# Causal attention with an exact row maximum: the maxima's rows are brought under Q by two DMAs over DRAM in place of four transposes and a copy

### What is the reference?

```
x  = attention input, 4096 tokens x 512, float32; 16 heads of 32
xn = layernorm(x)
q, k, v = split(xn @ w_qkv.T + b_qkv);  q, k = rope(q), rope(k)
scores = q k^T / sqrt(32), causal;  attn = softmax(scores) v
mlp = rmsnorm(silu(gate) * up) @ ternary(w_proj).T    # gate, up = split(x @ ternary(w_gate_up).T)
out = x + attn + mlp
```

### What does the change do?

The two parts of a group's maxima are stored by one DMA to a small DRAM tensor, four bytes at a time (2 rows x 4 blocks x 128 partitions), and loaded by a second DMA as two rows of 512 floats to their place under Q^T. ScalarE issues both: the store seven quads before the group begins, the load four quads before it, after waiting for the store to have landed. TensorE waits for the load ahead of the group's first scores. The transposes, the copies, and the waits that kept them apart from the folds in their shared PSUM bank are gone. The maxima run 16 quads ahead in place of 14, so two groups and not one are ready before the first scores.

```diff
--- before.py
+++ after.py
@@ -47,6 +47,7 @@
 QGROUP = 64
 GU_COLS = 2 * HT * KT * P
 DMA = 16
+MROWS = 2
 MASKED = -1.0e30
 SCALE = 1.0 / float(np.sqrt(np.float32(HD)))
 LN_EPS = 1e-5
@@ -64,6 +65,7 @@
         qk=dram("qk_split", [2, 2, HEADS // 8, 2, P, T], F32),
         v=dram("v_tokens", [NT, P, D], F32),
         y=dram("y_heads", [HEADS, P, NT, HD], F32),
+        nm=dram("max_rows", [HEADS * NG, MROWS, G], F32),
     )
 
 
@@ -823,14 +825,14 @@
     QUADS = NG * (NG + 1) // 2
     RUN = HEADS * QUADS
     MAXES = TPG * QUADS
-    LEAD = 14
+    LEAD = 16
+    STORE_LEAD, LOAD_LEAD = 7, 4
     AHEAD = LEAD * TPG
     RING = 10
     GROUPS = 4
     BANKS = 3
     FOLD_LAG = 3
     ROWS = 3 * HD
-    MROWS = 2
     LOADS = 13 * DMA
 
     quads = [(h, k, g, q) for h in range(HEADS) for k, g in enumerate(ORDER) for q in range(g + 1)]
@@ -893,13 +895,10 @@
 
         return NG * quads[n][0] + quads[n][1]
 
-    rows_at, limit = {}, RUN
-    for n in sorted(ended, reverse=True):
-        at = min(limit - 1, begins[ended[n]] - 3)
-        while at in fold_after or at in turn_in or at - 1 in turn_in:
-            at -= 1
-        assert at >= n + 2
-        rows_at[at], limit = ended[n], at
+    store_at, load_at = {}, {}
+    for n, kk in ended.items():
+        assert n + 2 <= begins[kk] - STORE_LEAD
+        store_at[begins[kk] - STORE_LEAD], load_at[begins[kk] - LOAD_LEAD] = kk, kk
 
     ctx = ExitStack()
     with ctx:
@@ -914,7 +913,7 @@
         pt = [sb(f"p{b}", [P, TPG, G], F32) for b in range(RING)]
         pmax = [sb(f"pmax{b}", [P, TPG, NG], F32) for b in range(2)]
         gmax = [sb(f"gmax{b}", [P, TPG], F32) for b in range(GROUPS)]
-        nm = [sb(f"nm{b}", [P, TPG, MROWS], F32R) for b in range(GROUPS)]
+        nm = [sb(f"nm{b}", [P, MROWS, TPG], F32R) for b in range(GROUPS)]
         acc = [sb(f"acc{b}", [P, 2, G], F32) for b in range(GROUPS)]
         ot = [sb(f"ot{b}", [P, G], F32) for b in range(GROUPS)]
         folds = sb("folds", [P, 2 * P], F32)
@@ -933,7 +932,9 @@
         out_stored = [sem(f"out_stored{b}") for b in range(2)]
         mx_ready, mx_read = sem("mx_ready"), sem("mx_read")
         gmax_ready = sem("gmax_ready")
-        nm_ready, nmt_ready, qrow_ready = sem("nm_ready"), sem("nmt_ready"), sem("qrow_ready")
+        nm_ready = sem("nm_ready")
+        row_stored = [sem(f"row_stored{b}") for b in range(GROUPS)]
+        row_loaded = [sem(f"row_loaded{b}") for b in range(GROUPS)]
         st_ready, p_ready = sem("st_ready"), sem("p_ready")
         pv_done = sem("pv_done")
         sum_done = sem("sum_done")
@@ -999,20 +1000,13 @@
                                      start=False, stop=True)
                 last.then_inc(mx_ready, 1)
 
-            def turn_maxima(kk):
-
-                pe.wait_ge(nm_ready, kk + 1)
-                for t in range(TPG):
-                    last = pe.transpose(misc[0:MROWS, t * P:(t + 1) * P], nm[kk % GROUPS][:, t, :].bitcast(F32),
-                                        K["ident"][:, :])
-                last.then_inc(nmt_ready, 1)
-
             def scores(n, j):
 
                 h, _, g, q = quads[n]
                 m, b = TPG * n + j, h % 2
                 if j == 0 and q == 0:
-                    pe.wait_ge(qrow_ready, group(n) + 1)
+                    kk = group(n)
+                    pe.wait_ge(row_loaded[kk % GROUPS], DMA * (kk // GROUPS + 1))
                 if m >= BANKS:
                     pe.wait_ge(p_ready, m - BANKS + 1)
                 kb, w, bank = TPG * q + j, width(n, j), st[m % BANKS]
@@ -1080,20 +1074,11 @@
                 last.then_inc(turn_done, 1)
 
             pe.wait_ge(ones_set, 2)
-            waiting = []
             for p in range(AHEAD):
                 max_chunk(p)
-                if p in ends:
-                    waiting.append((p + BANKS + 1, ends[p]))
-                if waiting and (p == waiting[0][0] or p == AHEAD - 1):
-                    kk = waiting.pop(0)[1]
-                    if kk >= 1:
-                        pe.wait_ge(qrow_ready, kk)
-                    turn_maxima(kk)
-            assert not waiting
             for j in range(TPG):
                 scores(0, j)
-            rows_free, folds_free = ahead_groups, 0
+            folds_free = 0
             for n in range(RUN):
                 ahead = coming(n)
                 for j in range(TPG):
@@ -1101,18 +1086,11 @@
                         scores(n + 1, j)
                     if j < len(ahead):
                         max_chunk(ahead[j])
-                if n in rows_at:
-                    pe.wait_ge(qrow_ready, rows_free)
-                    if folds_free > 0:
-                        pe.wait_ge(fold_read, folds_free)
-                    turn_maxima(rows_at[n])
-                    rows_free = rows_at[n] + 1
                 if n in turn_in:
                     turn_group(turn_in[n])
                 for m in together(n):
                     values(m)
                 if n in fold_after:
-                    pe.wait_ge(qrow_ready, rows_free)
                     if folds_free > 0:
                         pe.wait_ge(fold_read, folds_free)
                     fold_group(fold_after[n])
@@ -1126,11 +1104,20 @@
         @block.scalar
         def _(act):
 
-            def rows(kk):
-
-                b, g = kk // NG % 2, ORDER[kk % NG]
-                act.wait_ge(nmt_ready, kk + 1)
-                act.activation(qst[b][ROWS:ROWS + MROWS, g * G:(g + 1) * G], misc[0:MROWS, :], ACT.Copy).then_inc(qrow_ready, 1)
+            def store_rows(kk):
+
+                b = kk % GROUPS
+                act.wait_ge(nm_ready, kk + 1)
+                act.dma_start(S["nm"][kk].rearrange("r (t p) -> p (r t)", p=P),
+                              nm[b][:, :, :].rearrange("p r t -> p (r t)").bitcast(F32),
+                              allow_slow_non_contiguous=True).then_inc(row_stored[b], DMA)
+
+            def load_rows(kk):
+
+                b, h, g = kk % GROUPS, kk // NG, ORDER[kk % NG]
+                act.wait_ge(row_stored[b], DMA * (kk // GROUPS + 1))
+                act.dma_start(qst[h % 2][ROWS:ROWS + MROWS, g * G:(g + 1) * G].bitcast(F32),
+                              S["nm"][kk]).then_inc(row_loaded[b], DMA)
 
             def exps(n, blocks):
 
@@ -1164,7 +1151,9 @@
                 act.activation(folds[:, :], misc[:, 0:2 * P], ACT.Copy).then_inc(folded_ready, 1)
 
             for kk in range(ahead_groups):
-                rows(kk)
+                store_rows(kk)
+            for kk in range(ahead_groups):
+                load_rows(kk)
             exps(0, range(TPG))
             for n in range(RUN):
                 if n + 1 < RUN:
@@ -1175,8 +1164,10 @@
                     copy_products(n - 1)
                 if n + 1 < RUN:
                     exps(n + 1, range(2, TPG))
-                if n in rows_at:
-                    rows(rows_at[n])
+                if n in load_at:
+                    load_rows(load_at[n])
+                if n in store_at:
+                    store_rows(store_at[n])
             for n in tail:
                 unload_fold(n)
 
@@ -1257,10 +1248,10 @@
                 parts, m = nm[kk % GROUPS], gmax[kk % GROUPS]
                 pool.wait_ge(gmax_ready, kk + 1)
                 if kk >= GROUPS:
-                    pool.wait_ge(nmt_ready, kk - GROUPS + 1)
+                    pool.wait_ge(row_stored[kk % GROUPS], DMA * (kk // GROUPS))
                 pool.sem_inc(pool_gate, 1)
-                own.step(pool.tensor_copy(parts[:, :, 0], m[:, :]))
-                pool.tensor_tensor(parts[:, :, 1], m[:, :], parts[:, :, 0].bitcast(F32),
+                own.step(pool.tensor_copy(parts[:, 0, :], m[:, :]))
+                pool.tensor_tensor(parts[:, 1, :], m[:, :], parts[:, 0, :].bitcast(F32),
                                    ALU.subtract).then_inc(nm_ready, 1)
 
             for kk in range(ahead_groups):
```

### What did one profiled run look like?

The page is one execution under the profiler, slowest core; times in us unless marked ns, Lnnn a source line. Parts: engine busy times, 40 slices in busy tenths (PEclk is TensorE's granted clock), DMA queues, the critical chain, the costliest instruction groups (busy, mean ns, idle before and its releaser), DMA issues.

```text
span 3350.5 us, 62440 instructions
## 1 busy us (share of the span) xinstructions
PE 3123.9 (93%) x24304; PEld 2199.7 (66%) x24304; DVE 2042.0 (61%) x4172; ACT 1707.3 (51%) x3438; POOL 1778.1 (53%) x1064
## 2 busy tenths in 40 slices
PE   5777769999999959999999999999999999999998
PEld 4655548888888846666666666666666666666665
DVE  6787853333333327666666666766666666666662
ACT  3434433333333305666666665666666665666665
POOL 0000002222222206777778688677777777786886
PEclk9888889999999968999999999999999999999999
DMA  5646554111111171124034044043142241240400
GB/s 191 237 188 231 198 233 145 47 48 49 47 48 49 35 111 18 23 36 58 13 47 58 2 58 52 8 58 39 21 58 29 30 58 20 39 58 2 58 8 8
DMA packets 249186, 227.19 MB, mean 68 GB/s; under 512 B 206176, under 2 KB 206176, under 8 KB 238176
## 3 DMA queue, kind: packets, MB, share of 16 engines
q1 hardware_dynamic: 248928, 223.65, 29.9%
HBM read 135.53 MB, written 88.08 MB: 67 GB/s over the span
## 4 chain that ended last, share of the span: by engine, by line
PE 55%; DVE 5%; ACT 2%; issue 1%; DMA 1%; SPq 0%; DVEq 0%
PE mx L995 15%; PE st L1019 15%; PE pv L1033 13%; DVE pmax L1192 4%; PE misc L1056 3%; PE misc L1062 2%; PE misc L1070 1%; PE misc L1006 1%; ACT p L1147 1%; PE misc L1052 1%; PE misc L1045 1%; PE st L1022 1%; PE mx L998 1%; DVE yh L1219 1%; PE misc L1079 1%
## 5 line engine op out<-in xcount | busy, mean ns | idle before, releaser
L1192 DVE TENSOR_REDUCE pmax<-mx 128x1 f32<-128x512 f32 (+3 forms) x2304 | 1355.9, 638 | 678.2 <-PE mx L995 544.2
L1147 ACT ACTIVATE p<-st 128x512 f32<-128x512 f32 (+3 forms) x2304 | 1142.5, 584 | 771.9 <-PE st L1019 609.3
L1253 POOL TENSOR_TENSOR acc<-acc,p 128x1024 f32<-128x1024 f32 x544 | 1293.7, 2378 | 71.7 <-POOL acc L1253 31.0
L995 PE MATMUL mx<-kst,qst 96*128 96x512 f32 (+3 forms) x2304 | 941.5, 413 | 53.2 <-DMA vh<-v_tokens 35.5
L1019 PE MATMUL st<-qst,kst 98*128 98x512 f32 (+3 forms) x2304 | 942.6, 411 | 8.7 <-ACT p L1147 7.0
L1019 PEld LDWEIGHTS st<-qst,kst 98*128 98x128 f32 x2304 | 437.2, 190 | 302.2 <-issue 184.4
L995 PEld LDWEIGHTS mx<-kst,qst 96*128 96x128 f32 x2304 | 442.5, 192 | 211.4 <-DVE pmax L1192 127.0
L1033 PE MATMUL pv<-p,vh 128*32 128x512 f32 x3584 | 439.6, 600 | 0.9 <-ACT p L1147 0.8
L720 PE MATMUL gu<-m_x_hi,wt 128*128 128x512 f32 x1024 | 399.5, 390 | 23.5 <-DMA wt<-w_ternary 23.5
L721 PE MATMUL gu<-m_x_lo,wt 128*128 128x512 f32 x1024 | 399.3, 390 | 0.0
L775 POOL COPY sqa<-sq 128x512 f32<-128x512 f32 x8 | 4.9, 612 | 733.0 <-ACT sq L761 733.0
(11 more groups left out here) (111 smaller groups left out, 3696.9 us busy)
## 6 DMA issues: line engine op xcount, KB each, us to landing
qst<-qk_split SPq DMA_DIRECT2D x96, 256.0 KB, 12.2
kst<-qk_split SPq DMA_DIRECT2D x96, 256.0 KB, 17.5
qk_split<-e_hi SPq DMA_DIRECT2D x64, 256.0 KB, 2.0
qk_split<-e_lo SPq DMA_DIRECT2D x64, 256.0 KB, 2.3
wq<-w_mlp SPq DMA_DIRECT2D x8, 1536.0 KB, 10.0
w_ternary<-wqo SPq DMA_DIRECT2D x8, 1536.0 KB, 6.8
wt<-w_ternary SPq DMA_DIRECT2D x7, 1536.0 KB, 23.8
m_x_hi<-xn_split SPq DMA_DIRECT2D x9, 1024.0 KB, 4.8
```

The lines of the kernel that those rows point to most:

```text
L995: last = pe.matmul(mx[p % BANKS][:, 0:w], qst[b][0:ROWS, q], kst[b][0:ROWS, kc * G:kc * G + w], start=True, stop=kc < g)
L1147: act.activation(pt[n % RING][:, j, w], st[(TPG * n + j) % BANKS][:, w], ACT.Exp, scale=SCALE).then_inc(p_ready, 1)
L1192: dve.reduce_max(pmax[k % 2][:, t, kc:kc + 1], mx[p % BANKS][:, 0:w], axis=AX.X).then_inc(mx_read, 1)
L1253: own.step(pool.tensor_tensor(out, a, b, ALU.add))
```

### How long did it take before?

| | |
|---|---|
| Time, median of three (lowest to highest) | 3356.03 us (3351.28 to 3360.32) |
| Profiled execution: its time, its span | 3352.88 us, 3350.5 us |
| TensorE busy in 1400 to 1500, 2000 to 2100, 3000 to 3100 us | 98.56, 96.54, 99.27 of 100 us |
| VectorE busy in the same stretches | 67.81, 66.78, 69.56 us |
| ScalarE busy in the same stretches | 62.08, 59.92, 61.19 us |
| Transposes of the maxima (L1006) | 512, 0.27 us each from start to end, overlapping |
| Copies of the rows (L1133) | 128, 0.58 us each |
| Share of the 16 DMA engines in 2060 to 2070, 2070 to 2080, 2080 to 2090 us | 0.99, 0.99, 0.98 |
| Stores of 256 KB to DRAM (`qk_split`), issue to landing | 2.0 and 2.3 us, median |

### Did it help?

The edit cost 7.3% of the run time.

The changed kernel takes 3603.19 us (median of four runs, 3590.44 to 3614.55), against 3357.45 us before in the same runs: a ratio of 1.0734, 95% interval 1.0694 to 1.0773. It is 246 us slower. The profiled execution has a span of 3600.5 us and a mean granted TensorE clock of 0.928 (before: 3350.5 us and 0.969).

A forecast was written before the change was run, and what follows sets the result against it. TensorE was taken to bound the attention stage: 3356 - 68 (transposes) - 13 (row waits) + 15 (VectorE waits) + 8 (start) = 3298 us, about 3305 with small stalls; predicted 3308 us, range 3280 to 3440.

The forecast's parts named there:

- the removed work: Attention stage, TensorE's stream: four transposes per group leave, 0.53 us for each of 128 groups, 68 us in all.
- waits for VectorE: Attention stage: some of the gain comes back as waits for VectorE's banks, taken as 15 us.
- waits for the copied rows: Attention stage: the scores' wait for the copied rows, 13.4 us, goes too.
- 256 DMA issues: ScalarE: gains 256 issues, 110 us at 0.43 us each, against 75 us of copies lost; it has slack.
- the head changes as a few small stalls: Head changes: a few small stalls turn the sum of 3298 us into about 3305 us.
- The likeliest case: Head changes: queues share the DMA engines evenly, the store takes about 10 us and nearly fits; called somewhat likelier.
- The strongest way to the other side: 14 head changes: ScalarE stops up to some 20 us each behind SyncE's backlog, about 3480 us; slower given 0.35.
- the feared case: Head changes: ScalarE held by its issues or store behind SyncE's backlog, about 200 us added to 3298 us.
- the two DMAs at the start: Start: a store, then a load, about 2 us each and exposed; 8 us together with two more quads of maxima.

### Why was the prediction wrong?

The prediction was 3308 us, faster; the measured time is 3603 us, slower, and outside the range of 3280 to 3440.

**The main cause.** The rows come through the same 16 DMA engines as the loads of Q, K and V of a coming head, and the program stops in order for them. Two costs meet there. First, each store writes its 4 KB in 1,024 pieces of four bytes; with 32-byte pieces and the same leads the kernel took 3450.2 us, so 153 of the 246 us. With the four-byte stores instruction fetches took 1.81 us on average, 1.09 without, and signals of TensorE's matmuls came late (66 by over 1 us, none without); which of these costs how much is not shown. Second, one transfer of the exchange per head falls behind the burst of loads: a row load whose packets elsewhere are through in 1.1 us needed 10 to 13 us, and TensorE stopped for 4 to 7 us at each of 14 head changes, 83 us in all. Both are made dearer by the granted clock: 297.0 us of attention ran at the half level, against 3.9 us before. With the small pieces gone and seven eighths of Q and K taken out of the burst, the kernel took 3295.0 us, 50 us less than the kernel before with the same narrow loads (3345.3 us). So the two costs together are about 296 us (3603 to 3295, less the 12 us that the narrow loads give by themselves), against the 50 us that the change gains. How they split depends on which goes first: the small pieces are 153 us with the burst there and 199 us (3494.4 to 3295.0) with it narrowed.

**What was right in size, and in part by luck: the removed work.** The step said that 68 us of transposes and 13 us of waits leave TensorE's stream, that 15 us return as waits for VectorE and that the start costs 8 us: a gain of 58 us, to 3298 us. The kernel without the two costs gained 50 us. Its single terms do not hold as well. The 68 us took one group's 0.53 us for all; over the 128 groups the trace of the kernel before gives 59.7 us (0.53 us where products follow, 0.35 us where scores follow), and TensorE's busy time fell by 48.8 us. The 13.4 us of waits for the copied rows were waits of weight loads beside running matmuls; no matmul waited for these rows. Nor did 15 us return: the matmuls' own waits for VectorE, which are this line in the kernel before, were 11.7 us without the two costs.

```profile
PE mx L995 <- DVE pmax L1192: 16.0, 61, 0.4
```

That 256 DMA issues are no burden on ScalarE was right too.

**The step that failed: the head changes as a few small stalls.** The likeliest case gave them 7 us. The measured ones are 14 stops for the row load, 83 us, plus the half clock behind them. The forecast had looked at the store and judged that its 10 us nearly fit into three quads. It had not looked at the load, issued four quads ahead and just behind SyncE's twelve loads of Q and K. It also took the DMA engines to be busy with small pieces for the 30 us of a head change; in the trace of the kernel before they are busy with the 16 KB rows of Q and K until 2084 us, and V's 128-byte pieces come only then, to 2093 us. With Q and K's rows cut to 2 KB the stops for the row load were gone, with every small piece still there. TensorE computes scores one quad ahead of the exponentials, so the load has well under four quads: at one head change it was issued at 2175.5 us, needed at 2183.8 and seen as landed at 2189.6.

**The strongest way to the other side was named, but with another mechanism and price.** It had ScalarE held for up to 20 us at each head change by its issues or its store, about 3480 us. In the changed kernel ScalarE's issues took 0.23 to 0.50 us each, even while SyncE's own was held for 22.64 us, and it waited only 3.4 us for stores past the start. It was TensorE that waited, for the load. With leads four quads longer the feared case came true: ScalarE waited 269 us for stores in 15 pieces, and the kernel took 3817.4 us.

**Terms that were missing.** The four-byte pieces were priced by the time of their own landing, nothing for what they do to others: 153 us. The clock was not in the sum at all: most of the row load's stops, of about 6 us, had 13.7 to 17.1 us at half clock with them, 1 to 4 us of it inside the stop, so that some 6 us more were lost (an estimate: half of what lies behind the stop) and the price of a stop about doubled. And the two DMAs at the start were taken at 2 us each, 8 us with the extra maxima; the first scores came 14.4 us later, and 6.8 us later with 32-byte pieces.

The Trainium skill, DMA: Bandwidth & Descriptors, section Issuing engines are not separate DMA queues, says that DMAs of all issuing engines end up on the same 16 DMA engines and interleave. The trace agrees that they share them, and shows how coarse the sharing can be: with 4 KB on ScalarE's queue behind 3 MB on SyncE's it took 14.0 us until TensorE went on. The Trainium skill's same page, section Rules for kernel authors, says that a strided last dimension becomes one descriptor per element and should be made contiguous. The 133,632 packets for the 1.06 MB on ScalarE's queue agree (1,024 for each of 128 stores are 131,072 of them), and so do the 153 us.

### What carries over to other kernels?

Before a small exchange is moved from a busy engine to DMA, lay its issues over the timeline of all other DMA traffic, and price each where it falls behind a burst; what matters is the worst landing against the time to its first user, not the median. Here the exchange recurs eight times a head, and moving the leads or the burst only picked another transfer to be late. Write such exchanges in pieces as long as the layout allows, and count for every stop of a few us the slow clock that follows it.

### What did the runs show of the hardware that was not expected?

- Stores of four-byte pieces slow others for longer than their packets last. In the changed kernel the packets of one were through 1.6 us after its issue (median), yet instruction fetches that began 4 to 7 us after a store took 2.1 to 2.8 us on average, those 10 to 15 us after one 1.1 us. Writing the same 4 KB in 32-byte pieces removed all of it. Signals of TensorE's matmuls were late too, 66 of them by over 1 us against none. Why short writes have this tail is not shown; it was not tried where between 4 and 32 bytes it ends.
- The bulk of a queue, not its count of packets, held the other queue: with Q and K at 16 KB a row in the burst the row load took 10 to 13 us until its packets were through; with Q and K at 2 KB a row, and V's 128-byte pieces and the outputs as before, at most 2.7 us. Whether the length of the rows or their total counts was not told apart.
- Of the changed kernel's 14 stops for a row load, 4.2 to 7.1 us long, 13 had TensorE's clock at 1.2 GHz for 13.7 to 17.1 us, from 1 to 4 us before the work went on; behind them TensorE was busy without a gap while the clock stayed low. After the shorter stops, down to 1.2 us, it was low for 3.4 or 6.8 us, if at all.
